# Transposed scores on row quarters of TensorE, with a new order inside the attention slot

### Which function is being tuned?

```python
# x: (4, 512, 128); 16 heads of 8; LN = layernorm without weights
h = LN(x)
q, k = heads(h @ Wq + bq), heads(h @ Wk + bk)     # (4, 16, 512, 8)
p = softmax(q @ k.T * 128 ** -0.5)                # (4, 16, 512, 512)
x = x + merge(p @ k)                              # v = k
f = LN(x).reshape(2048, 128)
gate = softmax(f @ w_gate.T)                      # 8 experts
cw = the two largest gates of each token, in their places, else 0
y[e] = gelu(f @ W1[e] + b1[e]) @ W2[e] + b2[e]    # 128 -> 512 -> 128
x = x + sum over e of cw[:, e] * y[e]
```

### What does the change do?

The four transposed score matmuls of a slot take only the 32 partitions that hold their head, on both operands, and are issued together behind the slot's first maximum score, where the two pairs before stood behind the first and the second. The first MISC job of a slot is filled right behind them, a second one behind the values; the table of jobs by slot is changed, and a job for the transposed queries (`qr`) goes ahead of another of the same slot. On VectorE the slot's job is emptied behind the third maximum, and its other pieces are gathered behind that, ahead of the fourth. Two small instructions of the normalization (minus the mean, variance plus epsilon) move from VectorE to GpSimd, the router's transposed input gets a place of its own for three of the sequences, and GpSimd adds attention groups 0 and 1 ahead of the scatter instead of behind it.

```diff
             0: {2: ("x", 1), ...
-    IN_SLOT[b] = {2: ("out", b - 1, 3), 5: ("x2", b - 1), 7: ("lg", b - 1), 10: ("rk", b - 1), 12: ("out", b, 0),
-                  13: ("out", b, 1), 14: ("out", b, 2)}
+    IN_SLOT[b] = {2: ("out", b - 1, 3), 5: ("x2", b - 1), 6: ("out", b, 0), 7: ("lg", b - 1), 10: ("out", b, 1),
+                  11: ("rk", b - 1), 14: ("out", b, 2)}
     if b < B - 1:
-        IN_SLOT[b].update({0: ("x", b + 1), 1: ("pr", b + 1, 0), 3: ("pr", b + 1, 1), 6: ("k", b + 1, 0),
-                           8: ("k", b + 1, 1), 9: ("q", b + 1, 0), 11: ("q", b + 1, 1)})
+        IN_SLOT[b].update({0: ("x", b + 1), 1: ("pr", b + 1, 0), 4: ("pr", b + 1, 1), 8: ("k", b + 1, 0),
+                           9: ("q", b + 1, 0), 12: ("k", b + 1, 1), 13: ("q", b + 1, 1)})
...
-            return [j for j in (job, qr) if j is not None]
+            return [j for j in (qr, job) if j is not None]
...
 # GpSimd
     def inv_sqrt(b, ln):
...
+        link(pool.tensor_scalar(ve[:, ln, :], mv[:, ln, :, 1], EPS, None, ALU.add))
...
+        pool.tensor_scalar(minus[:, ln, :], mv[:, ln, :, 0], -1.0, None, ALU.mult)
...
+                for g in range(2):
+                    add_out(b, g)
                 scatter_all(b - 1)
-                for g in range(3):
-                    add_out(b, g)
+                add_out(b, 2)
...
 # VectorE: ln_aggregate loses the two tensor_scalar above
 # VectorE, slot
-                    for k in range(5):
-                        for bb, m in sm[k:k + 1]:
-                            row_max(bb, m)
-                        between(b, s, k)
-                        if k == 2:
-                            for job in misc_of_slot(b, s):
-                                empty_misc(job)
+                    for bb, m in sm[0:1]:
+                        row_max(bb, m)
+                    if b >= 1 and s == 11:
+                        choose(b - 1)
+                    for bb, m in sm[1:3]:
+                        row_max(bb, m)
+                    for job in misc_of_slot(b, s):
+                        empty_misc(job)
+                    behind_maxima(b, s)
+                    for bb, m in sm[3:]:
+                        row_max(bb, m)
...
 # TensorE
                 for k in (2 * pr, 2 * pr + 1):
-                    mm = pe.matmul(ST[:, n % 2, k % 2, :], kTm[:, b % 2, g, k, P * c:P * c + P], qT1[:, g % 2, :],
+                    rows_h = slice(32 * k, 32 * k + 32)
+                    mm = pe.matmul(ST[:, n % 2, k % 2, :], kTm[rows_h, b % 2, g, k, P * c:P * c + P], qT1[rows_h, g % 2, :],
                                    start=True, stop=True)
...
 # TensorE, slot
                     if s < 4 * G:
                         score_pair(b, s, 0)
-                    for bb, m in sm[1:2]:
+                        score_pair(b, s, 1)
+                    for job in misc_of_slot(b, s)[0:1]:
+                        fill_misc(job)
+                    for bb, m in sm[1:3]:
                         score_max(bb, m)
-                    if s < 4 * G:
-                        score_pair(b, s, 1)
-                    for bb, m in sm[2:3]:
-                        score_max(bb, m)
-                    for job in misc_of_slot(b, s):
-                        if job[0] != "qr":
-                            fill_misc(job)
                     if s >= 1 or b >= 1:
                         values(4 * G * b + s - 1)
-                    if qr_of_slot(b, s) is not None:
-                        fill_misc(qr_of_slot(b, s))
+                    for job in misc_of_slot(b, s)[1:2]:
+                        fill_misc(job)
                     for bb, m in sm[3:]:
                         score_max(bb, m)
```

More of the change, by code:

```diff
@@ L104, in preln_attention_moe @@
         x1 = sb("x1", [P, B, T, C], F32)
-        x2f = att[:, :, :].rearrange("p t c -> p (t c)")
         x2s32 = sb("x2s", [P, T, ROW], F32)
@@ L143, in preln_attention_moe @@
         xgT = sb("xgT", [P, 2, 4, 2, P], F16)
+        x2f = [xgT[:, 0, :, :, :].rearrange("p j a n -> p (j a n)").bitcast(F32)] * (B - 1) + [att[:, :, :].rearrange("p t c -> p (t c)")]
         grid_i = xgT[:, :, :, :, :].rearrange("p q j a n -> p (q j a n)").bitcast(I32)
@@ L276, in preln_attention_moe @@
         IN_SLOT = {
-            0: {2: ("x", 1), 3: ("pr", 1, 0), 4: ("pr", 1, 1), 6: ("k", 1, 0), 7: ("out", 0, 0), 8: ("k", 1, 1),
-                9: ("q", 1, 0), 10: ("q", 1, 1), 11: ("out", 0, 1), 14: ("out", 0, 2)},
+            0: {2: ("x", 1), 4: ("pr", 1, 0), 5: ("pr", 1, 1), 6: ("out", 0, 0), 8: ("k", 1, 0), 9: ("q", 1, 0),
+                10: ("out", 0, 1), 12: ("k", 1, 1), 13: ("q", 1, 1), 14: ("out", 0, 2)},
         }
         for b in range(1, B):
-            IN_SLOT[b] = {2: ("out", b - 1, 3), 5: ("x2", b - 1), 7: ("lg", b - 1), 10: ("rk", b - 1), 12: ("out", b, 0),
-                          13: ("out", b, 1), 14: ("out", b, 2)}
+            IN_SLOT[b] = {2: ("out", b - 1, 3), 5: ("x2", b - 1), 6: ("out", b, 0), 7: ("lg", b - 1), 10: ("out", b, 1),
+                          11: ("rk", b - 1), 14: ("out", b, 2)}
             if b < B - 1:
-                IN_SLOT[b].update({0: ("x", b + 1), 1: ("pr", b + 1, 0), 3: ("pr", b + 1, 1), 6: ("k", b + 1, 0),
-                                   8: ("k", b + 1, 1), 9: ("q", b + 1, 0), 11: ("q", b + 1, 1)})
+                IN_SLOT[b].update({0: ("x", b + 1), 1: ("pr", b + 1, 0), 4: ("pr", b + 1, 1), 8: ("k", b + 1, 0),
+                                   9: ("q", b + 1, 0), 12: ("k", b + 1, 1), 13: ("q", b + 1, 1)})
             else:
@@ L451, in inv_sqrt @@
                 pool.wait_ge(ln_ve[ln], b + 1)
+                if b >= 1:
+                    pool.wait_ge(ln_done[ln], T * b)
+                link(pool.tensor_scalar(ve[:, ln, :], mv[:, ln, :, 1], EPS, None, ALU.add))
                 if b == 0 and ln == 0:
@@ L454, in inv_sqrt @@
                     return
-                if b >= 1:
-                    pool.wait_ge(ln_done[ln], T * b)
+                pool.tensor_scalar(minus[:, ln, :], mv[:, ln, :, 0], -1.0, None, ALU.mult)
                 link(pool.tensor_tensor(rstd[:, ln, :], ve[:, ln, :], neg_half[:, :], ALU.pow))
@@ L585, in _ @@
             inv_sqrt(2, 0)
+            add_out(0, 0)
             ln_apply(2, 0)
-            add_out(0, 0)
             for i in range(3, 6):
@@ L705, in take_x2 @@
                 act.wait_ge(misc_full, misc_no["x2", b] + 1)
-                act.activation(x2f[:, :], MISC[:, :], ACT.Copy).then_inc(misc_free, 1)
+                act.activation(x2f[b], MISC[:, :], ACT.Copy).then_inc(misc_free, 1)
             def take_logits(b):
@@ L777, in _ @@
                         weights(b, s, 0)
+                        for job in misc_of_slot(b, s)[:-1]:
+                            empty_misc(job)
                         weights(b, s, 1)
-                    for job in misc_of_slot(b, s):
+                    for job in misc_of_slot(b, s)[-1:]:
                         empty_misc(job)
@@ L817, in ln_stats, with ln_aggregate @@
                 link(last)
-            def ln_aggregate(ln):
+            def ln_aggregate(b, ln):
+                if b >= 1:
+                    dve.wait_ge(ln_rstd[ln], b)
                 for t in range(T):
                     last = dve.bn_aggr(mv[:, ln, t, :], stats[:, ln, t, :])
-                link(last)
-                dve.tensor_scalar(minus[:, ln, :], mv[:, ln, :, 0], -1.0, None, ALU.mult)
-                dve.tensor_scalar(ve[:, ln, :], mv[:, ln, :, 1], EPS, None, ALU.add).then_inc(ln_ve[ln], 1)
+                last.then_inc(ln_ve[ln], 1)
             def first_apply():
@@ L1046, in second_stats, with behind_maxima @@
                 ln_stats(1, x1[:, b, :, :])
-            def between(b, s, k):
-                if b <= 1 and (s, k) == (6, 0):
+            def behind_maxima(b, s):
+                if b <= 1 and s == 5:
                     first_stats(b + 2)
-                if b <= 1 and (s, k) == (6, 2):
-                    ln_aggregate(0)
+                    ln_aggregate(b + 2, 0)
                 if b == 0:
                     return
-                if (s, k) == (3, 0):
+                if s == 3:
                     second_stats(b - 1)
-                if (s, k) == (3, 2):
-                    ln_aggregate(1)
-                if (s, k) == (8, 0):
+                    ln_aggregate(b - 1, 1)
+                if s == 8:
                     top_values(b - 1)
-                if (s, k) == (8, 2):
+                if s == 9:
                     top_experts()
-                if (s, k) == (9, 0):
+                if s == 10:
                     name_top(b - 1)
-                if (s, k) == (9, 2):
-                    choose(b - 1)
-                if (s, k) == (11, 0):
+                if s == 12:
                     count_new(b - 1)
-                if (s, k) == (11, 1):
                     add_up()
-                if (s, k) == (11, 2):
+                if s == 13:
                     open_blocks(b - 1)
```

(32 more changed lines are left out.)

### What does the profiler show before the change?

How to read it: one execution, slowest core, us unless ns; L and a number is a source line. 1 busy time by engine, 2 the same in 40 slices (tenths; PEclk the granted TensorE clock), 3 DMA queues, 4 the chain that set the end, 5 groups by cost and what they waited for, 6 DMA issues and landing times.

```text
span 375.4 us, 7485 instructions
## 1 busy us (share of the span) xinstructions
PE 325.0 (87%) x2513; PEld 169.9 (45%) x2513; DVE 260.8 (69%) x666; ACT 226.8 (60%) x293; POOL 162.5 (43%) x203
## 2 busy tenths in 40 slices
PE   7987798999988989989998899999899999999700
PEld 2422233323323333333433222323589999999700
DVE  6689787687878898787788988783548544448204
ACT  1417668999656875647775567678737656455300
POOL 4997154220087017037004505006633777774650
PEclk9999999999999999999999999999999999999955
DMA  3979401100101101000100340001334778688124
GB/s 119 339 189 222 79 2 31 29 0 0 30 1 28 30 0 52 7 3 0 36 21 23 91 173 0 1 2 35 107 124 130 261 242 260 226 282 275 37 60 150
DMA packets 32839, 34.67 MB, mean 92 GB/s; under 512 B 3098, under 2 KB 23618, under 8 KB 32804
## 3 DMA queue, kind: packets, MB, share of 16 engines
q1 hardware_dynamic: 30308, 29.06, 26.6%
q0 software_dynamic: 2496, 5.15, 4.2%
HBM read 10.69 MB, written 9.25 MB: 53 GB/s over the span
## 4 chain that ended last, share of the span: by engine, by line
PE 59%; DVE 26%; issue 5%; ACT 4%; DMA 3%; POOL 2%; SPq 0%; POOLq 0%; DVEq 0%; ACTq 0%
DVE q_aug L862 15%; PE AV L1263 13%; PE SM L1214 11%; PE ST L1335 10%; PE ST L1249 8%; PE ST L1317 3%; PE ST L1318 3%; PE ST L1319 3%; DVE q_aug L869 2%; DMA bqk<-L_attn_bk 2%; DVE stats L816 2%; PE MISC L1271 2%; ACT qT L663 1%; PE MISC L1236 1%; DVE x L1024 1%
## 5 line engine op out<-in xcount | busy, mean ns | idle before, releaser
L862 DVE TENSOR_REDUCE q_aug<-SM 128x1 f16<-128x512 f32 x240 | 153.4, 688 | 40.1 <-PE SM L1214 39.0
L771 ACT ACTIVATE probs<-ST 128x1024 f32<-128x1024 f32 x128 | 126.1, 1023 | 49.8 <-PE ST L1249 49.5
L1214 PE MATMUL SM<-kTm,qT 128*128 128x512 f16 x240 | 83.2, 383 | 14.5 <-DVE q_aug L862 9.1
L1249 PE MATMUL ST<-qT,kTm 128*128 128x512 f16 x256 | 75.3, 379 | 5.2 <-ACT qT L663 5.1
L560 POOL DMA_INDIRECT xs<-x2s,pos x32 | 31.8, 994 | 88.3 <-DVE pos L975 79.8
L1263 PE MATMUL AV<-probs,v_aug 128*32 128x512 f32 x512 | 68.2, 605 | 0.2 <-ACT probs L771 0.2
L1214 PEld LDWEIGHTS SM<-kTm,qT 128*128 128x128 f16 x240 | 19.7, 96 | 94.5 <-DVE q_aug L862 87.6
L1014 DVE TENSOR_TENSOR w<-ST,wblk 128x512 f32<-128x512 f32 x46 | 31.8, 691 | 37.9 <-PE ST L1319 37.0
L570 POOL DMA_INDIRECT yt<-w,dest x46 | 44.9, 975 | 20.3 <-issue 13.5
L1335 PE MATMUL ST<-w 128*128 x368 | 50.9, 282 | 0.0
L687 ACT ACTIVATE w<-w 128x512 f32<-128x512 f32 x46 | 28.9, 630 | 35.0 <-DVE w L1014 34.0
(11 more groups left out here) (173 smaller groups left out, 373.2 us busy)
## 6 DMA issues: line engine op xcount, KB each, us to landing
wblk<-wpk SPq DMA_DIRECT2D x46, 258.0 KB
xg<-xs SPq DMA_DIRECT2D x10, 260.0 KB
xs<-xg SPq DMA_DIRECT2D x4, 520.0 KB, 8.2
w<-L_ffn_W SPq DMA_DIRECT2D x1, 2048.0 KB, 11.4
kTm<-kT SPq DMA_DIRECT2D x32, 64.0 KB, 2.0
probs<-yt SPq DMA_DIRECT2D x4, 512.0 KB, 4.3
xt<-L_attn_x SPq DMA_DIRECT2D x4, 256.0 KB, 6.6
out<-x SPq DMA_DIRECT2D x4, 256.0 KB, 2.7
```

The costliest lines, as they stand in the source:

```text
L771: act.activation(probs[:, n % 4, :, :], ST[:, n % 2, :, :], ACT.Exp, scale=SCALE).then_inc(exp_done, 1)
L862: dve.tensor_reduce(q_aug[:, b % 2, m % 4, m // 4, 24:25], SM[m % 2][:, :], AX.X, ALU.max, negate=True).then_inc(sm_max, 1)
L1214: pe.matmul(SM[m % 2][:, :], qT0[:, b % 2, h // 4, P * (m % 4):P * (m % 4) + P], kTm[:, b % 2, h // 4, h % 4, :], start=True, stop=True).t ...
L1249: mm = pe.matmul(ST[:, n % 2, k % 2, :], kTm[:, b % 2, g, k, P * c:P * c + P], qT1[:, g % 2, :], start=True, stop=True)
```

### How fast was the old version?

| what | value |
|---|---|
| time, median of 3 (lowest to highest) | 378.32 us (377.88 to 379.81) |
| the profiled execution, its own time | 377.26 us |
| its span in the profile | 375.4 us |
| TensorE matmul busy | 325.0 us, 87% |
| VectorE busy | 260.8 us, 69% |
| ScalarE busy | 226.8 us, 60% |
| GpSimd busy | 162.5 us, 43% |
| chain that ended last, by engine | TensorE 59%, VectorE 26%, issue 5%, ScalarE 4%, DMA 3%, GpSimd 2% |

### What was predicted before the run?

The prediction took TensorE to set the pace in the slots, with VectorE the limit after the change. From 378.3 us it subtracted 24 us of slot gain, other terms about nothing, for 354 us, between 343 and 368.

### Faster or slower?

New time over old: 0.9683, so faster.

| | median | lowest to highest |
|---|---|---|
| before | 378.54 us | 377.88 to 379.81 |
| changed | 367.09 us | 363.69 to 367.98 |
| ratio | 0.9683 | 95% interval 0.9647 to 0.9719 |

A forecast was written before the change was run, and what follows sets the result against it.

The forecast's parts named there:

- the expert blocks are unchanged and start earlier by what the slots save: Expert blocks after the slots: same work, started earlier by the slots' whole saving, with no loss counted.
- TensorE sets the pace of the slots, and the quarters free 0.55 us of it: Slots: TensorE paces; four transposed score matmuls fall from some 0.85 to 0.25-0.3 us, freeing 35 us in 64 slots.
- VectorE becomes the limit, and two thirds of its idle time is gained: Slots: VectorE then limits; it idles 37.5 of 200 us, mostly behind maximum scores; two thirds counted as gained, about 24 us.
- Two small instructions on GpSimd cost about nothing: Normalization: moving two small instructions to GpSimd spares VectorE a little and lengthens the last normalization about as much.
- The way to a slower kernel: Slots: row quarters do not overlap, mode changes cost time, VectorE starves; 0.13 us more per slot, about 387 us; slower 0.09.

### Why the direction was right and the size was not

Forecast were 354 us, 24 less than before; measured were 367.09, 11.4 less. The slots gave 18.8 of the 24 us counted for them. The step that failed is that the expert blocks are unchanged and start earlier by what the slots save, a loss put at nothing: their start lost 9.4 us.

**The main cause.** Two effects stand against each other. In the slots, from the first to the last product with the values, the kernel went from 231.3 to 212.5 us. At the start of the expert blocks it lost 9.4 us of this. On GpSimd the eight scatters of the third sequence's tokens (one every 1.28 us) stand ahead of the last additions of attention's output, and these stand ahead of the normalization that the expert blocks wait for. In the kernel before, VectorE computed the scatters' positions in slot 12 of the last sequence; they began 8.8 us ahead of the last product with the values, and were over before the last addition's operand was ready. Now the positions come in slot 15, the scatters begin 0.8 us ahead of that product, and the operand, ready at 248.4 us, waits for the last scatter until 254.5. So TensorE stands idle for 7.3 us instead of 0.95 (6.4 us lost), and then works at a granted clock of 0.50, 1.2 GHz, from 259 to 268 us (3.0 us lost in the rest of the span). With the router's steps, which give the positions, moved up to three slots earlier the kernel took 361.8 us, and with the additions also put ahead of the last two scatters 358.7 us: 8.4 us are back, and the span is 18.6 us shorter than before, all that the slots saved. With the gap filled by dummy matmuls and nothing else, the clock stayed at 1.00 and the kernel took 364.6 us: the clock is worth 2.5 us by the medians, whose intervals overlap, and about 2.9 in the traces, the wait itself the rest.

The Trainium skill, "TensorE: Matmul & The Clock Gate", section "What's actually happening", says that the array's clock is throttled by default and released by activity. This trace agrees: 0.50 after the idle stretch, 1.00 there with dummy work.

**TensorE sets the pace of the slots, and the quarters free 0.55 us of it.** Half right. Four transposed scores were put at 0.25 to 0.3 us; they take 0.40 from start to end. From the two maximum scores ahead of the transposed ones to the slot's job TensorE needs 0.87 us with quarters (161.51 to 162.38) and 1.30 without (161.30 to 162.60), so 0.43 us are freed, 27 us in 64 slots. But the pace was not set by TensorE's work alone: it was set by TensorE and VectorE waiting for each other over two score buffers. The quarters alone, in the old order, moved the time by nothing that shows (ratio 1.0016, 0.9978 to 1.0054). On top of the new order they shorten the slots by 5.4 us (217.9 without, 212.5 with them), in a profile with a low clock at their start, and by 6.9 in that of the kernel with dummy matmuls behind them, which kept its clock there (211.0).

The Trainium skill, "TensorEngine Tiling (Array Packing)", section "Key Properties", says that a change of tiling mode drains the engine. The trace agrees: from 100 to 200 us the first load of the four quarters waits 0.23 to 0.42 us, and in the slot at 161.51 us the first load behind them 0.23; with whole-array products in the same order, 26 of the 28 first loads of the four in that stretch wait for nothing.

**The source of the gain, which the prediction put down to the quarters, is the order.** With all of the change but the quarters the slots took 217.9 us, 13.4 less than before. Only both halves of it work: TensorE's new order alone gave 4.1 us in the slots, all that is not TensorE's order (VectorE's, ScalarE's and GpSimd's new order and the new table of jobs) alone 3.0; no run takes that half apart. That the slots' total came near its forecast is thus in part luck: the quarters, on which it was counted, shorten the slots by 1.0 us alone and by 5.4 to 6.9 with the order. The likely reason that the halves need each other, read from the traces and not tested by itself, is that they fit together: TensorE does four transposed scores and a job while VectorE takes the first maxima, and VectorE does its other pieces while TensorE multiplies with the values.

**VectorE becomes the limit, and two thirds of its idle time is gained.** Right in kind, with the share too high: of its 39.0 us of waits for maximum scores over the span 16.2 were gained, some two fifths, and the slots became 18.8 us shorter where 24 were counted. VectorE's busy share from 45 to 235 us went from 81% to 89% (154.8 and 168.7 of 190), and these waits there from 32.0 to 18.0 us.

**Two small instructions on GpSimd cost about nothing.** From the last statistics to the last normalization 0.3 us were added (3.06 and 3.34 us), a small part of the loss.

**The way to a slower kernel**, quarters that do not overlap, did not come: four run in 0.40 us.

### What carries over to other kernels?

When a stage gets shorter, list what the next stage needs from the engines that were not sped up, and when they can deliver: here a queue of scatters that used to end in time came to stand ahead of the one operand that the next stage waits for. An order on one engine is worth little without its counterpart on the engine that it trades buffers with; test halves and whole. Packing small matmuls paid here where four stood together and the engine was the limit; in pairs between other work the waits around them took nearly all of it.

### What did the runs show of the hardware?

Packing the transposed scores in pairs of row quarters shortens each pair from 0.59 to 0.39 us, and the time did not change (379.68 us, ratio 1.0016); the loads of the transposed scores idled 32.3 us from 45 to 235 us, where it had been 8.4. Four together freed 0.43 of 1.30 us.

TensorE's clock fell not only in the gap. In the profile of the changed kernel it stood at 0.50 from 30 to 35 us as well, in the first slots, where TensorE had been busy for 3.0 of 4.0 us (24 to 28) and 1.0 of 2.0 (28 to 30), and no wait there was over 0.6 us. With the same code there, the kernel with dummy work in its later gap kept 1.00, and the one with the router's steps and the last additions earlier had 0.50 there again. At the start of the expert blocks the clock fell to 0.50 behind waits of only 1.33 us (the kernel before with the quarters and nothing else) and 1.05 us (the kernel before with TensorE's new order and nothing else), and the rest of the span took 106.7 and 105.8 us. Behind 1.28 us (the changed kernel with the router's steps and the last additions earlier) and 0.95 us (the kernel before) it stayed at 1.00, with 102.8 and 103.3 us. What tips it was not found.
